# Batch 1's q and k ahead of batch 0, scratch with its head halves apart, and transposes and exponentials two steps behind the scores

### Which function is being tuned?

```python
h = _adaln(x, t_vec, Wss1, bss1)
qkv = _linear(h, Wqkv, bqkv).reshape(B, L, 3, nh, hd)
q = qkv[:, :, 0].transpose(0, 2, 1, 3)
k = qkv[:, :, 1].transpose(0, 2, 1, 3)
v = qkv[:, :, 2].transpose(0, 2, 1, 3)
scores = jnp.einsum('bhqd,bhkd->bhqk', q, k) / jnp.sqrt(jnp.asarray(hd, x.dtype))
scores = scores + attn_mask + attn_bias
scores = jnp.where(key_padding_mask[:, None, None, :], big_neg, scores)
w = jax.nn.softmax(scores, axis=-1)
attn_out = jnp.einsum('bhqk,bhkd->bhqd', w, v)
attn_out = attn_out.transpose(0, 2, 1, 3).reshape(B, L, H)
x = x + _linear(attn_out, Wproj, bproj)
h2 = _adaln(x, t_vec, Wss2, bss2)
m = _linear(jax.nn.gelu(_linear(h2, Wmlp1, bmlp1), approximate=False), Wmlp2, bmlp2)
return x + m
```

### Which lines change?

In program order, k of batch 1 and the modulation products of the second layer norm are made ahead of batch 0, behind q of batch 1, and q and k of batch 1 are saved there (`save_both(1)`); ScalarE's loads of the second stack half for t=1 move behind the rounding of k. The scratch holds the two halves of the heads apart, with the columns of the weights and biases in the matching order. Transposes and exponentials take pair s-2 in step s, so that pair 5 of the last batch leaves the tail.

```diff
-    parts = nc.dram_tensor("qk_parts", (B, 4, 2, D, HALF, S), F32, kind="Internal").ap()
+    parts = nc.dram_tensor("qk_parts", (B, 4, 2, 2, D, HALF // 2, S), F32, kind="Internal").ap()
     pad_scores = nc.dram_tensor("pad_scores", (B, S), F32, kind="Internal").ap()
...
-            heads = slice(4 * half, 4 * half + 4)
             for r, sides in ((0, slice(Q_HI, K_HI + 1)), (1, slice(Q_HI, K_LO + 1, 2)), (2, slice(Q_LO, K_HI + 1, 2))):
                 row = 64 * half + r * D
-                src = parts[bass.ds(b, 1), sides, t, :, heads].rearrange("o x d m n -> d (o x) (m n)")
+                src = parts[bass.ds(b, 1), sides, t, half].rearrange("o x d m n -> d (o x) (m n)")
                 eng.dma_start(stack[row:row + D, t].rearrange("d s m n -> d s (m n)").bitcast(F32),
...
             eng.wait_ge(split, t + 1)
-            eng.dma_start(parts[0, x0:x0 + 2, t].rearrange("x d h n -> (d h) x n"),
+            eng.dma_start(parts[0, x0:x0 + 2, t].rearrange("x a d m n -> (a d m) x n"),
                           qk[:, x0:x0 + 2, t].bitcast(F32)).then_inc(first_saved[t], 16)
...
-            return w[:, c, 0:2 * H].rearrange("p (t d h m) -> p t h m d", h=2, m=4, d=D)[:, :, half]
+            return w[:, c, 0:2 * H].rearrange("p (t h d m) -> p t h m d", h=2, m=4, d=D)[:, :, half]
...
-                sp.dma_start(parts[bass.ds(b, 1), x0:x0 + 2].rearrange("o x j d h n -> (o d h) (x j) n"),
+                sp.dma_start(parts[bass.ds(b, 1), x0:x0 + 2].rearrange("o x j a d m n -> (o a d m) (x j) n"),
                              qk[:, x0:x0 + 2].rearrange("p x j n -> p (x j) n").bitcast(F32)).then_inc(parts_saved, 16)
...
-            def next_stack(b):
+            def save_both(b):
                 sp.wait_ge(q_split, 2 * b + 2)
...
                 save_side(b, K_HI)
+
+            def next_stack(b, saved=False):
+                if not saved:
+                    save_both(b)
                 for t in range(2):
...
             load_x(3)
+            save_both(1)
             load_w2(0)
             load_x(4)
-            next_stack(1)
+            next_stack(1, saved=True)
             with sp.Fori(1, B - 6) as b:
...
             round_weights(wproj_raw, wproj_hi[:])
-            load_first(act, 1)
+            act.wait_ge(first_saved[0], 32)
+            load_rows(act, 0, 0, 1)
+            act.wait_ge(qkv_bias_ready, 1)
+            round_q(1)
+            round_k(1, job_x)
+            load_rows(act, 0, 1, 1)
             act.wait_ge(consts_ready, 1)
             install_v(0, 0)
-            act.wait_ge(qkv_bias_ready, 1)
-            round_q(1)
             normalize_x(2, 2)
...
             def batch(b, odd, prev=True, prev2=True, nxt=True, nxt2=True, nxt3=True, chunk=None, chunk_next=None,
-                      w2_part=None, k_ps=job_y):
+                      w2_part=None):
                 for s in range(PAIRS):
-                    if s == (0 if k_ps is job_y else 3) and nxt:
-                        round_k(b + 1, k_ps)
+                    if s == 0 and nxt and prev:
+                        round_k(b + 1, job_y)
                     if s == 1 and prev:
...
                     for half in range(2):
-                        if s >= 3:
-                            exp_unit(b, s - 3, half)
+                        if s >= 2:
+                            exp_unit(b, s - 2, half)
                         elif prev:
-                            exp_unit(b - 1, s + 5, half)
+                            exp_unit(b - 1, s + 6, half)
                     if s == 7 and nxt3:
...
-            batch(0, 0, prev=False, prev2=False, k_ps=job_x)
+            batch(0, 0, prev=False, prev2=False)
             act.wait_ge(qkv_bias_ready, 2)
...
             for half in range(2):
-                exp_unit(B - 1, 5, half)
+                exp_unit(B - 1, 6, half)
             evacuate_attn(B - 1, 0)
             round_attn(B - 2)
-            for p in (6, 7):
+            for p in (7,):
                 for half in range(2):
...
             dve.wait_ge(ld_rows, 16 * 5)
-            dve.tensor_copy(qk_rows_apart.rearrange("t (d h m) -> t m h d", d=D, h=2),
+            dve.tensor_copy(qk_rows_apart.rearrange("t (h d m) -> t m h d", d=D, h=2),
                             qk_rows.rearrange("t (m h d) -> t m h d", d=D, h=2)).then_inc(qk_rows_ready, 1)
...
             split_q(1)
+            split_k(1, job_x)
             shift_of(2)
+            add_mod_bias(1)
             dve.wait_ge(w_split, 10)
...
-            def batch(b, prev=True, prev2=True, nxt=True, nxt2=True, nxt3=True, chunk=None, chunk_next=None, k_ps=job_y):
+            def batch(b, prev=True, prev2=True, nxt=True, nxt2=True, nxt3=True, chunk=None, chunk_next=None):
                 for s in range(PAIRS):
...
                     bias_and_max(b, 2 * s + 1)
-                    if s == (0 if k_ps is job_y else 3) and nxt:
-                        split_k(b + 1, k_ps)
+                    if s == 0 and nxt and prev:
+                        split_k(b + 1, job_y)
                     if s == 0 and nxt3:
...
                         split_attn(b - 2)
-                    if s == 1 and not prev:
-                        add_mod_bias(1)
                     if s == 2 and nxt3:
...
-            batch(0, prev=False, prev2=False, k_ps=job_x)
+            batch(0, prev=False, prev2=False)
             batch(1, prev2=False)
...
             q_tiles(1)
+            pe.wait_ge(v_evacuated, 1)
+            k_tiles(1, job_x)
+            pe.wait_ge(qkv_bias_sum, 1)
+            modulation(1, ld_wss2)
             pe.wait_ge(consts_ready, 1)
...
                     scores(b, s)
-                    if s >= 3:
-                        transpose_scores(b, s - 3)
+                    if s >= 2:
+                        transpose_scores(b, s - 2)
                     elif prev:
-                        transpose_scores(b - 1, s + 5)
+                        transpose_scores(b - 1, s + 6)
                     if s == 0 and prev:
...
                         transpose_attn(b - 2)
-                    if s == 0 and not prev:
-                        pe.wait_ge(qkv_bias_sum, 1)
-                        modulation(1, ld_wss2)
                     if s == 1 and nxt:
                         v_tiles(b + 1, job_y)
-                    if s == 2 and not prev:
-                        pe.wait_ge(v_evacuated, 1)
-                        k_tiles(1, job_x)
                     if s == 2 and prev2:
...
-            transpose_scores(B - 1, 5)
             attend(B - 1, 0)
...
```

### What does the profiler show before the change?

The page is one execution under the profiler, slowest core; times in us unless marked ns, Lnnn a source line. Parts: engine busy times, 40 slices in busy tenths (PEclk is TensorE's granted clock), DMA queues, the critical chain, the costliest instruction groups (busy, mean ns, idle before and its releaser), DMA issues.

```text
span 557.2 us, 19345 instructions
## 1 busy us (share of the span) xinstructions
PE 524.9 (94%) x6408; PEld 463.3 (83%) x6408; DVE 421.1 (76%) x1632; ACT 316.1 (57%) x666; POOL 340.6 (61%) x348
## 2 busy tenths in 40 slices
PE   3778899999999999999999999999999999999998
PEld 3767688787787887887878878779999999999997
DVE  4547788898989899899899898747665676666753
ACT  4316577677667777778777777683343222442240
POOL 4739798889889889889999888761112111121100
PEclk9959999999999999999999999999999999999999
DMA  8685876876876876877787485000000010000101
GB/s 289 179 161 104 167 116 146 176 131 124 171 143 111 173 152 104 162 171 114 170 174 120 109 168 80 3 2 20 19 19 19 19 38 19 19 19 19 38 21 39
DMA packets 38892, 56.05 MB, mean 101 GB/s; under 512 B 4742, under 2 KB 31692, under 8 KB 38860
## 3 DMA queue, kind: packets, MB, share of 16 engines
q1 hardware_dynamic: 37360, 53.53, 46.8%
q10 hardware_dynamic: 1500, 2.13, 1.7%
HBM read 34.63 MB, written 20.99 MB: 100 GB/s over the span
## 4 chain that ended last, share of the span: by engine, by line
PE 85%; DMA 5%; DVE 4%; issue 3%; ACT 2%; SPq 1%; DVEq 0%; POOL 0%; ACTq 0%
PE trans_ps L1054 11%; PE attn_ps L1070 10%; PE scores_ps L1038 10%; PE job_y L985 5%; PE attn_ps L985 5%; PE attn_ps L986 5%; PE attn_ps L987 5%; PE job_y L986 4%; PE job_y L987 4%; PE scores_ps L985 4%; PE scores_ps L987 4%; PE scores_ps L986 4%; PE job_y L994 3%; DMA stack<-qk_parts 2%; DVE shifted L805 2%
## 5 line engine op out<-in xcount | busy, mean ns | idle before, releaser
L356 POOL TENSOR_TENSOR shifted<-shifted,row_max 128x512 f32<-128x512 f32 x256 | 260.6, 1044 | 45.1 <-DVE row_max L805 44.7
L805 DVE CUSTOM_DVE_ANT_0 shifted<-scores_ps,bias 128x256 f32<-128x256 f32 x512 | 186.4, 420 | 42.3 <-PE scores_ps L1038 38.9
L1054 PE MATMUL trans_ps<-ident,shifted 64*128 64x64 f32 x2048 | 86.9, 224 | 4.3 <-issue 2.2
L1054 PEld LDWEIGHTS trans_ps<-ident,shifted 64*128 64x128 f32 x2048 | 78.6, 139 | 10.4 <-issue 10.1
L351 POOL TENSOR_TENSOR ln_rs<-ln_ve,minus_half 128x2 f32<-128x2 f32 x32 | 22.4, 701 | 102.9 <-DVE ln_ve L692 102.9
L510 ACT ACTIVATE more_probs<-trans_ps 128x512 f32<-128x512 f32 x128 | 69.6, 599 | 24.8 <-PE trans_ps L1054 24.7
L510 ACT ACTIVATE probs_t<-trans_ps 128x512 f32<-128x512 f32 x128 | 69.4, 597 | 25.1 <-PE trans_ps L1054 23.7
L1038 PE MATMUL scores_ps<-stack 49*128 49x256 f32 x512 | 65.4, 331 | 13.3 <-DMA stack<-qk_parts 9.8
L462 ACT ACTIVATE hT<-job_y,mod 128x256 f32<-128x256 f32 x32 | 16.3, 562 | 103.6 <-PE job_y L994 103.5
L1038 PEld LDWEIGHTS scores_ps<-stack 49*128 49x128 f32 x512 | 40.0, 187 | 35.9 <-issue 27.9
L985 PE MATMUL attn_ps<-w_hi,gelu_hi 128*128 128x256 f32 x240 | 68.3, 284 | 0.0
(11 more groups left out here) (179 smaller groups left out, 1271.8 us busy)
## 6 DMA issues: line engine op xcount, KB each, us to landing
stack<-qk_parts SPq DMA_DIRECT2D x186, 128.0 KB
qk_parts<-qk SPq DMA_DIRECT2D x30, 512.0 KB, 6.0
tokens<-in_x_dram SPq DMA_DIRECT2D x16, 256.0 KB, 5.0
out_dram<-result SPq DMA_DIRECT2D x15, 256.0 KB, 2.1
probs_t<-in_L_cond_Wmlp_dram SPq DMA_DIRECT2D x1, 1024.0 KB, 8.1
stack<-pad_scores SPq DMA_DIRECT2D x64, 4.0 KB
result<-in_L_cond_Wmlp_dram SPq DMA_DIRECT2D x4, 256.0 KB, 5.8
shifted<-in_L_cond_Wqkv_dram SPq DMA_DIRECT2D x1, 768.0 KB, 7.2
```

Source lines behind the costliest of these rows:

```text
L356: pool.tensor_tensor(s, s, row_max[:, u, :].unsqueeze(2).to_broadcast([P, 2, S]), ALU.subtract).then_inc(shift_done, 1)
L805: dve.tensor_tensor_reduce(out=shifted[:, u % 8, qt], in0=scores_ps[SCORE_BANKS[u]][:, qt], in1=bias[:, qt], scale=1.0, scalar=-FLT_MAX, o ...
L1054: last = pe.transpose(trans_ps[half][:, k, (2 * kt + qt) * 64:(2 * kt + qt + 1) * 64], shifted[rows, 2 * (p % 4) + k, qt, kt * P:(kt + 1) ...
```

### How long did it take before?

| | before |
|---|---|
| median of 3 runs | 558.93 us (558.11 to 561.26) |
| profiled execution, its own time | 559.07 us |
| span of its profile | 557.2 us |
| TensorE (PE) busy | 524.9 us, 94% |
| VectorE (DVE) busy | 421.1 us, 76% |
| GpSimd (POOL) busy | 340.6 us, 61% |
| ScalarE (ACT) busy | 316.1 us, 57% |
| share of the chain that ended last | PE 85%, DMA 5%, DVE 4%, issue 3%, ACT 2% |

### What happened to the run time?

Change in run time: +0.54%.

The changed kernel took 563.33 us (median of 20 runs, 558.42 to 565.9), the kernel before 558.99 us (20 runs, 556.64 to 561.26). The ratio is 1.0054, 95% interval 1.0039 to 1.0070, so 2.2 to 3.9 us slower. The quotient of the two medians is larger, 1.0078, as eleven of the changed kernel's 20 runs took 563.12 us or more; the means, 562.24 and 559.07 us, give 1.0057. The profiled execution took 560.48 us and is one of the quicker ones; its span is 558.7 us, 1.5 us above the 557.2 us of before, so its trace shows less of the loss than the medians.

A forecast was written before the change was run, and what follows sets the result against it. From batch 1 on TensorE was taken to set the pace, so only its idle time at the start counted. Sum: 558.9 - 8.7 + 1.0 - 0.6 + 0.5 = 551.1 us; predicted 551 us, 80% range 547 to 556.

The forecast's parts named there:

- the gain at the start: Start of batch 1: k(1) and modulation moved into TensorE's first wait cost nothing; 8.5 to 9 us gained, 8.7 in the sum.
- two steps bring nothing: Steady state: two steps of lag instead of three gain nothing; 0.5 us in all allowed for tighter steps.
- The rival: Each of 15 batches loses some 0.8 us where a transpose waits for a late shift: 12 us, giving 562 us; slower 0.04.
- 4% case: Whole kernel: the chance of 0.04 given to a slower time, against 0.87 for faster by over 0.5%.
- The waits for loads: Start: TensorE waits twice for stack loads, 9.8 us; the second, batch 1's, comes from its late split and save.
- the start of batch 1: End of batch 0, bound by GpSimd's twelve shifts: last transposes free near 46 us, batch 1 starts near 48 to 49 against 57.4.
- The batch 1 term: Batch 1: a fresh start on GpSimd's backlog takes back about 1 us of the gain.
- The pair of transposes that leaves the bound part: Bound part: one pair of transposes fewer there, 0.6 us gained.
- The layout: Scratch: the halves laid apart keep 4 KB rows and should not move the time.

### Why was the prediction wrong?

**The main cause.** The forecast was 551 us, 8 us faster; the kernel became slower, 563.33 against 558.99 us by the medians, 0.54% by the ratio over all runs. What turned the sign is the lag of two steps between scores and transposes together with the place of two side jobs on GpSimd. Alone on the kernel before, the two-step lag costs 1.13% (565.96 against 559.95 us). Taken back in the changed kernel it leaves a gain of 0.49% (557.73 us). With the lag kept and only the two side jobs placed one shift later, the kernel took 557.2 us, 0.58% faster than before. The parts multiply up: 0.9951 x 1.0113 = 1.0063, against 1.0054 measured. But 557.2 us, too, lies outside the forecast range of 547 to 556 us: of the 12 us by which the forecast missed, some 6 are the lag and some 5 the gain at the start, which was forecast much too large.

**The first step that failed: "two steps bring nothing", 0.5 us allowed for tight places.** The prediction read one pair in one batch, whose shift ended 1.2 us before its transposes would run, and took that slack for all. GpSimd shifts the two heads of a pair one after the other, and the add of the projection bias stands between the two shifts of pair 6, and those transposes now started 0.62 us behind the scores instead of 0.34, in every batch: periods of 20.54 us instead of 20.35. The split of the second MLP weights (w2) stands with the layer norm's rstd between the two shifts of pair 3, and made it 0.91 us, in four batches: 21.16 instead of 20.26 us in three of them. The 0.5 us of the sum were about 6 us. TensorE has little idle time to take this up (busy 97.8 of 100 us before), so each such delay went into the time.

Both places could be read in the trace of the kernel before, where the lag was still three steps. In its timelines the first shift of each of these GpSimd rows is the second one of pair 6 (batch 7) and of pair 3 (batch 10):

```profile
197.84 3.04 POOL L356 TENSOR_TENSOR shifted<-shifted,row_max 128x512 f32<-128x512 f32 x3
...
198.84 0.71 PE L1054 MATMUL trans_ps<-ident,shifted 64*128 64x64 f32 x16
...
252.13 4.04 POOL L356 TENSOR_TENSOR shifted<-shifted,row_max 128x512 f32<-128x512 f32 x4
...
252.77 0.66 PE L1054 MATMUL trans_ps<-ident,shifted 64*128 64x64 f32 x16
```

In the changed kernel the transposes came 1.29 us (pair 6) and 1.19 us (pair 3) behind the start of the shift that they needed. Laid on these rows, that is 199.13 us instead of 198.84 and 253.32 instead of 252.77 us: 0.29 and 0.55 us late, nearly the 0.28 and 0.57 us measured.

**The rival was right in kind.** The prediction named late shifts as the way to the other side, at 0.8 us in each of 15 batches. They were 0.2 us in most batches and 0.7 to 0.9 us in those with w2. That its 562 us came near the measured 563.33 us is luck: it set 12 us of loss against 8 us of gain, where the runs show about 6 us against about 3. To call a slower kernel a 4% case without having read pairs 3 and 6 was the mistake in the chances.

**The waits for loads: right.** q and k of batch 1 made and saved ahead of batch 0 took away the wait of batch 1 and cut TensorE's waits for the stack from 9.8 to 1.8 us.

**The second step that failed: the start of batch 1, "48 to 49 us", set by GpSimd's shifts, a gain of 8.7 us.** In the trace of the changed kernel it was 52.81 us, a gain of 4.6 us. Over all runs with the three-step lag put back, which leave the cost of the lag out, this part of the change with its new layout was worth 0.49%, 2.7 us, where the forecast had 8.7 less 1.0, 7.7 us. The twelve shifts did end late, at 48.15 us and not near 46, but they did not hold TensorE up. The last five, and the transposes of pair 5 that need them:

```profile
43.11 5.04 POOL L360 TENSOR_TENSOR shifted<-shifted,row_max 128x512 f32<-128x512 f32 x5
...
50.49 0.71 PE L1061 MATMUL trans_ps<-ident,shifted 64*128 64x64 f32 x16
```

The trace has no wait of TensorE for a shift in batch 0. It waited 2.7 us there for row maxima, and its 24 matmuls for v and q stood 0.21 us apart at half clock and not 0.12 us as at full clock, 2.2 us in all. The prediction had the clock of the kernel before at half for the whole stretch between the two waits; in its trace it was half only from 31.7 to 42.1 us and full from there to 51 us.

Four traces with q and k made early and no work added inside batch 0 differ in its length, in the mean clock over it, and in VectorE's wait for the tokens of batch 3:

```
                                     batch 0   clock   wait for tokens
20 matmuls added ahead of batch 0    20.4 us   0.83    none
the changed kernel                   21.1 us   0.76    0.82 us
side work one shift later            23.0 us   0.70    1.90 us
three-step lag put back              24.8 us   0.59    2.30 us
```

Clock and token wait go together here, so these traces do not part them. With 34 further matmuls inside batch 0 the clock was 1.00 from 25 to 38 us and 0.87 over batch 0, VectorE waited 2.22 us for the tokens, and batch 1 started at 57.32 us with the added work. How the missing 4 us divide between clock, token load and TensorE's order stays open.

**The batch 1 term, "about 1 us": right in size, by another cause.** The period of batch 1 grew from 19.01 to 19.80 us, but with the lag put back it was 19.01 us again, early q and k and all. It was mainly the w2 split in batch 1, not GpSimd's backlog: with the side work one shift later the period was 19.18 us.

**The pair of transposes that leaves the bound part, "0.6 us gained": not seen.** From batch 15's start to the end took 216.3 us before and 216.8 us after; with the three-step lag put back it was 217.0 us. With two steps TensorE waited once 1.1 us for the low part of the attention output there.

**The layout "should not move the time": right within the measurement.** Alone it gave a ratio of 0.9983 (0.9966 to 1.0000).

### What carries over to other kernels?

When a pipeline is made a stage shorter, the slack has to be read at every step of the period, above all where a helper engine has side work queued between the two halves of what the bottleneck waits for; the tightest place counts, not a typical one. Before giving up the shorter lag, move the side work behind the pair: here that was worth about 6 us. It made the shorter lag harmless, not useful: 557.2 us, against 557.73 us with the longer lag. And a load that is taken off the path gives its wait back only as far as the next thing in that stretch lets it; here a token load and a halved clock stood there, and which of the two held it was not shown.

### What did the runs show that was not expected?

The mean granted clock of a run varies from run to run, and with q and k early the time goes with it; in the profiled runs nearly all of the half clock lies in the first 70 us. With the three-step lag put back, the three quickest runs (553.91 to 555.1 us) had a mean clock of 0.987 to 0.988 and the two slowest (559.97 and 561.67 us) 0.976 and 0.973. A clock of 0.973 instead of 0.988 over 560 us is about 17 us more at half clock (0.015 x 560 / 0.5), for some 7 us more time. The 26 runs of the kernel before beside them lay between 0.981 and 0.988 and show hardly a trend. The changed kernel's 20 runs had 0.978 to 0.994: the nine quicker ones 0.988 to 0.994, the eleven slower ones 0.978 to 0.988. Which is cause and which effect is not shown, as the clock was also at 0.50 while TensorE only waited (28.45 to 31.70 us in the kernel before). That the clock alone does not make the spread is seen with the 54 added matmuls (20 ahead of batch 0, 34 in it): the clock was 0.994 to 1.000 in all seven runs, and they took 559.95 to 565.9 us. The Trainium skill, "TensorE: Matmul & The Clock Gate", section "What's actually happening", says that the number of slow matmuls at the start of one and the same kernel varies from run to run; the mean clocks of these runs vary as well, from 0.973 to 0.988 in the kernel with the three-step lag put back.

In the changed kernel the clock fell to 0.50 (1.2 GHz) at 24.8 us, while TensorE was at work (busy 13.02 of the 14 us from 14 to 28 us), was full again (2.4 GHz) while TensorE idled half of the time, and fell again at 31.6 us. Windows of the changed kernel:

```profile
24.80:28.20 3.40, 3.40 (x19) 3.40 (x17) 1.70 (x6) 0.84 (x2) 1.67 (x3) 0.50 1.02 153
28.20:31.60 3.40, 1.76 (x17) 1.66 (x15) 1.19 (x6) 2.52 (x5) 0.00 (x0) 1.00 1.06 144
31.60:38.40 6.80, 5.11 (x28) 4.43 (x30) 3.59 (x18) 0.57 (x1) 3.48 (x4) 0.50 1.07 290
```

Work moved into a gap can itself run at half clock, as k of batch 1 did here from 25.5 to 28.0 us. Why the clock fell there, these traces do not show.
